# A post-norm decoder layer: the entry of the experts reordered, the residual added by TensorE, the last statistics read from PSUM

## The chip, the cores and the metric

One Trainium2 chip, all 8 NeuronCores, each with its own two of the 16 sequences and no traffic between them. The time is that of the slowest core in device microseconds, lower is better.

## What is computed

Three sublayers on x (16 x 128 x 256, f32), each added to x and followed by a LayerNorm without weights: self-attention (32 query heads on 8 key heads of width 8), a cross-attention block in rounded fp8 (16 heads of width 128, in pairs), and a mixture of experts. The change lies where the second sublayer ends, in the third, and in the last norm:

```
x = layernorm(x + xattn(x, ctx))                 # cat = fp8(clip(attn / smooth)); cat @ wproj * scale
logits = x @ gate_w.T                            # 32 experts; rw = softmax, top 4 of sigmoid, w normalised
a = silu(x @ Wg[e]) * (x @ Wu[e]) * cw.T         # 32 experts of 96, and 16 chunks of 128, scaled by 0.05
x = layernorm(x + a @ Wd)
```

## The kernel before

A core holds its two batches as `xres` (128 tokens on partitions, 2 x 256). Stage A is the self-attention, L the norms and roundings, B the cross-attention, C the experts. Each engine runs one program written out by hand; semaphores connect them, and the order within an engine is the order of the calls. `Chain.link` makes VectorE wait for its own last instruction. The eight PSUM banks are assigned by hand.

Stage B runs 16 halves (`HALVES`); two make a unit (`UNITS` = 8), which ends in an output product. For the last half: probabilities are scaled on GpSimd (L863), turned on TensorE (`turn_p`, L1137), kept by ScalarE (`keep_p`, L940), weighted (`weigh`, L1144, which waits for that copy), scaled on VectorE (`scaled`, L997), rounded (`fp8_magic`, L644 to 646: clip, mask, scale; `rounding_adds`, L1009; `rounding_ends`, L1012), multiplied by wproj (`out_product`, L1159), and added into `xres` (`add_out`, L1017). The last unit does this in two half products, s = 0 and 1; `at_end` hooks let stage C begin between them.

Stage C's entry, per batch b: `bn_stats` (L1384), `Norm.moments` (aggregate, L173), `Norm.root` on GpSimd (`veps` L168, power L170), `Norm.apply` (L177), `turn_x` on TensorE (L1481), the high part x_h on ScalarE (L1334), the low part x_l on VectorE (L1395), six products for the logits (L1489 to 1491). Batch 0 goes through it between the two half products, batch 1 after the last. Then `route` on VectorE (L1412 to 1442) makes the weights of the experts, with `gate(0)` and `gate(1)` inside it; TensorE turns them (`turn_weights`, L1498) and ScalarE keeps them (cwT, L1357).

The 40 tiles of weights (384 KB each) are loaded by SyncE into 8 buffers. Each is split in two terms: high by ScalarE (`split`, L1323), low by GpSimd (`split_low`, L1307) or, for the first `AHEAD` = 3 tiles, by VectorE (`first_low`, L1391). `up(t)` on TensorE is 12 products (L1513 to 1515) into a G and a U bank; ScalarE takes the silu of G (L1350), VectorE multiplies by U (`gate`, L1404). `weights(d)` (L1522) spreads the routing weights, VectorE multiplies (`hidden`, L1455), ScalarE takes the high part (`hidden_high`, L1361), VectorE the low one (L1457), and `down(d)` (L1530 to 1532, six products) adds into the two output banks. `hidden_after` sets how far d lags behind t: 3 steps for t < 8, 2 for t < 12, then 1; so two hidden parts fall into steps 8 and 12, and `weights` of the second waits for the first's L1455. For t < 13 (`early`) `up(t)` stands ahead of the hidden work, later behind it. The tail: add `xres` and the output bank (L1469), statistics (L1470), aggregate, root, apply, store.

Of the kernel before, what the change touches and what calls it, by code (L numbers as in the profile page):

```python
# [633 lines left out]
UNITS = PAIRS * NB  # L634
# [148 lines left out]
def stage_b(nc, a, sem, sb, banks, xres, ident, e, a_done):  # L783
# [3 lines left out]
    HALVES = 2 * UNITS  # L787
# [193 lines left out]
    def vector(dve, meanwhile, then, at_end):  # L981
# [75 lines left out]
        scaled(HALVES - 2)  # L1057
        sums(HALVES - 1)
        add_out(UNITS - 2)
        for s in range(2):  # L1060
            if s == 1:
                at_end(dve, 0)
                scaled(HALVES - 1)
            rounding_begins(UNITS - 1, s)
            rounding_adds(UNITS - 1, s)
            rounding_ends(UNITS - 1, s)
        at_end(dve, 1)
        add_out(UNITS - 1)

    def tensor(pe, meanwhile, at_end):  # L1070
# [133 lines left out]
        pe.wait_ge(y_used, UNITS - 2)  # L1204
        out_product(UNITS - 2)
        turn_p(HALVES - 1)
        pe.wait_ge(y_used, UNITS - 1)
        out_product(UNITS - 1, range(1))
        weigh(HALVES - 1)
        at_end(pe)  # L1210
        out_product(UNITS - 1, range(1, 2))

    s = Stage()
# [6 lines left out]
TILES = E_TILES + NCH * CH // P  # L1220
CHUNK_SCALE = 0.05
WTILE = 2 * KC * P + D
RAWS, SPLITS, AHEAD = 8, 8, 3
GATED = 4


# [15 lines left out]

def stage_c(nc, a, sem, sb, banks, xres, stats, ident, norm, e, a_done, B):

    bank_x, bank_l, bank_w = (banks[0], banks[3]), banks[1], banks[2]
    bank_hid = banks[2]
    part = lambda d: slice(d % 2 * NT, (d % 2 + 1) * NT)
    bank_out, bank_c, bank_g, bank_u = banks[0:2], banks[3], banks[4:6], banks[6:8]
# [7 lines left out]
    x_normed, x_turned, x_high, x_low = sem("c_normed"), sem("c_turned"), sem("c_x_high"), sem("c_x_low")  # L1256
    logit_ready, max_ready, exp_ready, stack_ready = (sem("c_" + n) for n in ("logit_ready", "max_ready", "exp_ready", "stack_ready"))
    cwT_ready, cwT_kept = sem("cwT_ready"), sem("cwT_kept")
    w_first = sem("e_w_first")
    w_high, w_ready, tile_done, sum_ready = sem("e_w_high"), sem("e_w_ready"), sem("e_tile_done"), sem("e_sum_ready")  # L1260
    g_ready, u_ready, c_ready = sem("g_ready"), sem("u_ready"), sem("c_ready")
    silu_ready, gated_ready, hid_ready, h_high, h_low = (sem(n) for n in ("silu_ready", "gated_ready", "hid_ready", "h_high", "h_low"))
# [4 lines left out]
    FIRST = 2 * NB  # L1267

    def w_split(eng, t):
        if t < AHEAD:  # L1270
            eng.wait_ge(w_first, t + 1)
        else:
            eng.wait_ge(w_ready, t - AHEAD + 1)
# [27 lines left out]
    def gpsimd(pool):  # L1301
        def split_low(t):
            k = t % SPLITS
            pool.wait_ge(w_high, t + 1)
            if t >= SPLITS:
                pool.wait_ge(tile_done, t - SPLITS + 1)
            pool.tensor_tensor(w_l[k][:], e.raw[t % RAWS][:], w_h[k][:].bitcast(F32), ALU.subtract).then_inc(w_ready, 1)  # L1307

        for b in range(NB):
            norm.root(pool, b, FIRST + b)  # L1310
        for t in range(AHEAD, TILES):
            split_low(t)
        for b in range(NB):
            norm.root(pool, b, FIRST + NB + b)
# [16 lines left out]
    def scalar(act):  # L1331
        def split_x(b):
            act.wait_ge(x_turned, b + 1)
            act.activation(e.x_h[:, :, own(b)], bank_x[b % 2][:, 0:D].rearrange("p (c t) -> p c t", c=KC), ACT.Copy).then_inc(x_high, 1)  # L1334

        split_x(0)
        for t in range(2, AHEAD):
            split(act, t)
        for b in range(1, NB):
            split_x(b)  # L1340
        act.wait_ge(max_ready, 1)
        for b in range(NB):
            act.activation(route_psum["prob"][:, b, :], e.small["logit"][:, b, :], ACT.Exp, bias=e.negmax[:, b:b + 1],
                           accum_out=e.rowsum[:, b:b + 1])
        act.activation(route_psum["key"], e.small["logit"][:], ACT.Exp, scale=-1.0).then_inc(exp_ready, 1)
        def up(t):
            act.wait_ge(g_ready, t + 1)
            if t >= 2:
                act.wait_ge(gated_ready, t - 1)
            act.activation(sg[t % 2][:], bank_g[t % 2][:, 0:NT], ACT.Silu).then_inc(silu_ready, 1)  # L1350
            if t + AHEAD < TILES:
                split(act, t + AHEAD)

        def hidden_high(d):
            if d == 0:
                act.wait_ge(cwT_ready, 1)
                act.activation(e.cwT[:], bank_w[:, 0:NT], ACT.Copy).then_inc(cwT_kept, 1)  # L1357
            act.wait_ge(hid_ready, d + 1)
            if d >= 2:
                act.wait_ge(tile_done, d - 1)  # L1360
            act.activation(hid_h[d % 2][:], bank_hid[:, part(d)], ACT.Copy).then_inc(h_high, 1)  # L1361

        for t in range(STEPS):
            if early[t]:
                up(t)
            for d in hidden_in[t]:
                hidden_high(d)
            if not early[t] and t < TILES:
                up(t)

    chains = {}

    def enter(dve, b, part):

        (enter_norm, enter_low)[part](dve, b)

    def enter_norm(dve, b):
        link = chains.setdefault("dve", Chain(dve, c_dve)).link
        x = xres[:, b, :]
        if b == 0:  # L1380
            dve.wait_ge(gate_high, 1)
            dve.tensor_tensor(e.gate_l[:], e.gate[:], e.gate_h[:].bitcast(F32), ALU.subtract).then_inc(gate_low, 1)
        dve.wait_ge(B.added, UNITS - NB + b + 1)
        link(dve.bn_stats(stats[:, b, :], x))  # L1384
        norm.moments(dve, stats, b)
        first_low(dve, b)
        norm.apply(dve, x, x, b, FIRST + b).then_inc(x_normed, 1)

    def first_low(dve, t):
        dve.wait_ge(w_high, t + 1)  # L1390
        dve.tensor_tensor(w_l[t][:], e.raw[t][:], w_h[t][:].bitcast(F32), ALU.subtract).then_inc(w_first, 1)  # L1391

    def enter_low(dve, b):
        dve.wait_ge(x_high, b + 1)
        dve.tensor_tensor(e.x_l[:, :, own(b)], bank_x[b % 2][:, 0:D].rearrange("p (c t) -> p c t", c=KC),  # L1395
                          e.x_h[:, :, own(b)].bitcast(F32), ALU.subtract).then_inc(x_low, 1)

    def vector(dve):
# [7 lines left out]
        def route():  # L1406
# [23 lines left out]
            gate(0)  # L1430
# [4 lines left out]
            gate(1)  # L1435
            link(dve.tensor_tensor(prob, prob, ap_bcast(rowsum[:], 2, NE), ALU.mult))

            high = e.cw_stack[:, :, :, 0, :]
# [4 lines left out]
                                     op0=ALU.mult, op1=ALU.subtract).then_inc(stack_ready, 1)  # L1443

        for b in range(1, NB):
            enter_norm(dve, b)
            if b == NB - 1:
                for t in range(NB, AHEAD):
                    first_low(dve, t)
            enter_low(dve, b)  # L1450
        route()
        def hidden(d):
# [41 lines left out]
    def tensor(pe):  # L1494
# [8 lines left out]
        def up(t):  # L1503
            k, p = t % SPLITS, t % 2
            w_split(pe, t)
            if t >= 2:
                pe.wait_ge(silu_ready, t - 1)
            for m, (bank, ready) in enumerate(((bank_g[p], g_ready), (bank_u[p], u_ready))):
                if m == 1 and t >= 2:
                    pe.wait_ge(gated_ready, t - 1)  # L1510
                for c in range(KC):
                    col = slice((m * KC + c) * P, (m * KC + c + 1) * P)
                    pe.matmul(bank[:, 0:NT], w_h[k][:, col], e.x_h[:, c, :], start=(c == 0), stop=False)  # L1513
                    pe.matmul(bank[:, 0:NT], w_l[k][:, col], e.x_h[:, c, :], start=False, stop=False)  # L1514
                    mm = pe.matmul(bank[:, 0:NT], w_h[k][:, col], e.x_l[:, c, :], start=False, stop=(c == KC - 1))  # L1515
                mm.then_inc(ready, 1)
# [7 lines left out]
        def down(t):  # L1524
# [124 lines left out]
```

## Time and profile before

| | us |
|---|---|
| median of 2 runs (288.26 to 289.03) | 288.65 |
| the profiled execution | 288.29 |
| its span on core 5, the slowest (others 284.9 to 286.4) | 286.4 |
| busy in the span: TensorE, VectorE, ScalarE, GpSimd | 242.0, 188.5, 190.0, 162.2 |
| chain that ended last: TensorE, ScalarE, VectorE, GpSimd | 50%, 21%, 16%, 7% |

The times in rows count from the start of the span. PE is TensorE, PEld its weight load, DVE VectorE, ACT ScalarE, POOL GpSimd. Stages A, L and B fill the span to about 178 us, the experts from there on. "[idle before <-releaser]" gives how long the engine had stood still ahead of a row and whose instruction ended that.

### The profile page before, as it was taken

The numbers are of one execution on the slowest core, as the hardware profiler recorded it, in microseconds if no ns is written. First come the engines' busy times: TensorE is split into PE (matmuls) and PEld (weight loads), VectorE is DVE, ScalarE is ACT, GpSimd is POOL, SyncE is SP. The second block draws the span as 40 slices with busy tenths as digits, with TensorE's granted clock in tenths as the row PEclk, the third lists the DMA queues.
The fourth block names the chain that finished last, engine by engine and source line by source line (L and its number), as shares of the span: only waits on it lengthen the run. The fifth ranks groups of instructions, "written<-read, shape, count | busy, mean of one in ns | idle before, by whom it ended". The sixth has DMA issues, their size and how long they took to land.

```text
span 286.4 us, 5077 instructions; the slowest of 8 cores (284.9 to 286.4 us)
## 1 busy us (share of the span) xinstructions
PE 242.0 (84%) x1624; PEld 207.7 (73%) x1624; DVE 188.5 (66%) x563; ACT 190.0 (66%) x537; POOL 162.2 (57%) x199
## 2 busy tenths in 40 slices
PE   2788988768898998989997657599898999999991
PEld 1466555657677877868785534489898999999991
DVE  0669775889565768687778687475545555555554
ACT  1189984249899899988989651286654656666520
POOL 3077002543757885785757211169674988887822
PEclk9989999999999999999999995589999999999997
DMA  4540900291004999605004001327743566650001
GB/s 105 134 143 26 262 10 0 72 268 30 0 5 115 283 329 358 232 13 73 2 0 73 2 1 56 110 61 213 177 149 119 161 172 174 195 181 5 2 0 37
DMA packets 11147, 31.13 MB, mean 109 GB/s; under 512 B 2545, under 2 KB 4338, under 8 KB 10482
## 3 DMA queue, kind: packets, MB, share of 16 engines
q1 hardware_dynamic: 9280, 19.53, 23.5%
q0 software_dynamic: 1296, 11.01, 13.8%
q10 hardware_dynamic: 546, 0.27, 0.5%
q8 instruction: 13, 0.21, 0.3%
q14 instruction: 12, 0.10, 0.1%
HBM read 32.65 MB, written 0.26 MB: 115 GB/s over the span
## 4 chain that ended last, share of the span: by engine, by line
PE 50%; ACT 21%; DVE 16%; POOL 7%; issue 4%; DMA 1%; POOLq 0%; ACTq 0%; DVEq 0%
PE bank L1513 7%; PE bank L1515 7%; PE bank L1514 7%; ACT sb_probs L269 4%; PE bank L1144 3%; ACT sb_normed L910 3%; PE bank L1530 3%; PE bank L1532 3%; PE bank L1531 3%; ACT sb_b_probs L934 2%; POOL sb_b_nrstd L855 2%; ACT sb_pT_h L276 2%; PE bank L1522 2%; PE bank L1159 2%; ACT sb_normed L914 2%
## 5 line engine op out<-in xcount | busy, mean ns | idle before, releaser
L1307 POOL TENSOR_TENSOR sb_e_wl<-sb_e_raw,sb_e_wh 128x768 fp32r<-128x768 f32 x37 | 68.6, 1861 | 24.1 <-ACT sb_e_wh L1323 24.1
L1513 PE MATMUL bank<-sb_x_h,sb_e_wh 128*128 128x256 f32 x160 | 45.7, 286 | 0.0
L1514 PE MATMUL bank<-sb_x_h,sb_e_wl 128*128 128x256 f32 x160 | 45.3, 283 | 0.0
L1515 PE MATMUL bank<-sb_x_l,sb_e_wh 128*128 128x256 f32 x160 | 45.3, 283 | 0.0
L1361 ACT ACTIVATE sb_e_hid_h<-bank 128x256 fp32r<-128x256 f32 x40 | 15.4, 385 | 33.4 <-DVE bank L1455 31.1
L1323 ACT ACTIVATE sb_e_wh<-sb_e_raw 128x768 fp32r<-128x768 f32 x40 | 33.7, 844 | 0.0
L1513 PEld LDWEIGHTS bank<-sb_x_h,sb_e_wh 128*128 128x128 f32 x160 | 30.9, 193 | 0.1
L1514 PEld LDWEIGHTS bank<-sb_x_h,sb_e_wl 128*128 128x128 f32 x160 | 30.8, 192 | 0.0
L1515 PEld LDWEIGHTS bank<-sb_x_l,sb_e_wh 128*128 128x128 f32 x160 | 30.7, 192 | 0.0
L1457 DVE TENSOR_TENSOR sb_e_hid_l<-bank,sb_e_hid_h 128x256 fp32r<-128x256 f32 x40 | 17.0, 425 | 19.5 <-ACT sb_e_hid_h L1361 19.5
L863 POOL TENSOR_TENSOR sb_b_probs<-sb_b_probs,sb_b_precip 128x256 f32<-128x256 f32 x32 | 19.8, 639 | 16.8 <-DVE sb_b_precip L992 16.8
L934 ACT ACTIVATE sb_b_probs<-bank,sb_b_negmax 128x128 f32<-128x128 f32 x64 | 23.0, 391 | 7.7 <-DVE sb_b_negmax L987 7.7
L971 DVE BATCH_NORM_STATS2 sb_b_st<-bank 128x6 f32<-128x128 f32 x96 | 21.7, 285 | 9.0 <-PE bank L1083 5.7
L168 POOL TENSOR_SCALAR sb_ln_veps<-sb_ln_mv 128x1 f32<-128x1 f32 x8 | 3.0, 379 | 42.0 <-DVE sb_ln_mv L173 41.8
L910 ACT ACTIVATE sb_normed<-bank,sb_b_nbias,sb_b_nrstd 128x128 f32<-128x128 f32 x64 | 24.3, 478 | 1.4 <-POOL sb_b_nbias L856 1.4
L1455 DVE TENSOR_TENSOR bank<-sb_e_gated,bank 128x256 f32<-128x256 f32 x40 | 17.1, 428 | 11.5 <-PE bank L1522 11.5
L1082 PE MATMUL bank<-sb_w,sb_xq_h 128*128 128x512 f32 (+1 forms) x64 | 21.9, 359 | 3.2 <-DVE sb_xq_l L770 3.2
L1530 PE MATMUL bank<-sb_e_wh,sb_e_hid_h 128*128 128x256 f32 x80 | 22.8, 286 | 0.8 <-DVE sb_e_hid_l L1457 0.8
L855 POOL TENSOR_TENSOR sb_b_nrstd<-sb_b_nvar,sb_b_minus_half 128x6 f32<-128x6 f32 x16 | 22.4, 1399 | 1.3
L1404 DVE TENSOR_TENSOR sb_e_gated<-sb_e_sg,bank 128x256 f32<-128x256 f32 x40 | 16.8, 421 | 8.9 <-PE bank L1515 6.2
L1532 PE MATMUL bank<-sb_e_wh,sb_e_hid_l 128*128 128x256 f32 x80 | 22.7, 283 | 0.0
L1531 PE MATMUL bank<-sb_e_wl,sb_e_hid_h 128*128 128x256 f32 x80 | 22.6, 282 | 0.0
(197 smaller groups left out, 677.0 us busy)
## 6 DMA issues: line engine op xcount, KB each, us to landing
sb_e_raw<-w_tiles SPq DMA_DIRECT2D x40, 384.0 KB, 3.4
sb_w<-w_pairs POOLq DMA_DIRECT2D x4, 1536.0 KB, 9.3
sb_sel<-sel POOLq DMA_DIRECT2D x1, 2560.0 KB, 13.4
sb_wc_raw<-wc_pairs SPq DMA_DIRECT2D x4, 512.0 KB, 5.1
sb_wp<-wproj_pairs POOLq DMA_DIRECT2D x4, 512.0 KB, 8.8
sb_xT<-xT SPq DMA_DIRECT2D x1, 256.0 KB, 4.4
sb_w_o<-w_oT SPq DMA_DIRECT2D x1, 256.0 KB, 4.6
sb_xres<-x SPq DMA_DIRECT2D x1, 256.0 KB, 6.4
```

The costliest lines, as they stand in the source:

```text
L855: link(pool.tensor_tensor(nrstd[:, s], nvar[:, s], e.minus_half[:], ALU.pow))
L910: ins = act.activation(normed[:, s, i, :], bank_q[s][:, i * XD:(i + 1) * XD], ACT.Identity, bias=nbias[:, s, i:i + 1], scale=nrstd[:, s, i ...
L934: ins = act.activation(probs[:, s, i, :], bank_s[s][:, i * P:(i + 1) * P], ACT.Exp, bias=negmax[:, s, i:i + 1], accum_out=psum_[:, s, i:i ...
L1082: pe.matmul(out, e.x_h[:, b, kind, c, :], w8[gp % 2][:, c, cols], start=(c == 0), stop=False)
L1307: pool.tensor_tensor(w_l[k][:], e.raw[t % RAWS][:], w_h[k][:].bitcast(F32), ALU.subtract).then_inc(w_ready, 1)
L1323: act.activation(w_h[k][:], e.raw[t % RAWS][:], ACT.Copy).then_inc(w_high, 1)
L1513: pe.matmul(bank[:, 0:NT], w_h[k][:, col], e.x_h[:, c, :], start=(c == 0), stop=False)
L1514: pe.matmul(bank[:, 0:NT], w_l[k][:, col], e.x_h[:, c, :], start=False, stop=False)
L1515: mm = pe.matmul(bank[:, 0:NT], w_h[k][:, col], e.x_l[:, c, :], start=False, stop=(c == KC - 1))
L1530: pe.matmul(out, hid_h[p][:, own(b)], wd_h, start=(t == 0), stop=False)
L1531: pe.matmul(out, hid_h[p][:, own(b)], wd_l, start=False, stop=False)
L1532: mm = pe.matmul(out, hid_l[p][:, own(b)], wd_h, start=False, stop=(t == TILES - 1))
```

## The change

Stage B's end: `weigh` of the last half and `turn_x(0)` go ahead of the first half product on TensorE. On VectorE, batch 0's statistics come ahead of the first rounding, its norm inside it, gate_l and x_l at the end; `scaled` of the last half follows the whole first rounding. Low parts: `first_low` is gone; GpSimd makes tile 0's when batch 0 is normed, the others when batch 1 is. ScalarE splits tiles 2 to 5 (not only 2) ahead of the routing, and for the later ones the split stands behind `hidden_high`. TensorE multiplies `xres` by the identity into the output banks (`keep_x`), and `down` accumulates onto that; the logits go to bank 7, so the second tile's U product waits for `max_ready`. The last statistics and norm read the output banks. Three gates stand in `route`.

```
         add_out(UNITS - 2)
-        for s in range(2):
-            if s == 1:
-                at_end(dve, 0)
-                scaled(HALVES - 1)
-            rounding_begins(UNITS - 1, s)
-            rounding_adds(UNITS - 1, s)
-            rounding_ends(UNITS - 1, s)
+        at_end(dve, 0)
+        rounding_begins(UNITS - 1, 0)
         at_end(dve, 1)
+        rounding_adds(UNITS - 1, 0)
+        rounding_ends(UNITS - 1, 0)
+        scaled(HALVES - 1)
+        rounding_begins(UNITS - 1, 1)
+        rounding_adds(UNITS - 1, 1)
+        rounding_ends(UNITS - 1, 1)
+        at_end(dve, 2)
         add_out(UNITS - 1)
...
         turn_p(HALVES - 1)
+        weigh(HALVES - 1)
+        at_end(pe)
         pe.wait_ge(y_used, UNITS - 1)
         out_product(UNITS - 1, range(1))
-        weigh(HALVES - 1)
-        at_end(pe)
         out_product(UNITS - 1, range(1, 2))
...
-    bank_x, bank_l, bank_w = (banks[0], banks[3]), banks[1], banks[2]
+    bank_x, bank_l, bank_w = (banks[0], banks[3]), banks[7], banks[2]
...
-        for b in range(NB):
+        norm.root(pool, 0, FIRST)
+        pool.wait_ge(x_normed, 1)
+        split_low(0)
+        for b in range(1, NB):
             norm.root(pool, b, FIRST + b)
-        for t in range(AHEAD, TILES):
+        pool.wait_ge(x_normed, NB)
+        for t in range(1, TILES):
             split_low(t)
...
-        for t in range(2, AHEAD):
+        for t in range(2, FIRST_SPLITS):
             split(act, t)
...
             act.activation(sg[t % 2][:], bank_g[t % 2][:, 0:NT], ACT.Silu).then_inc(silu_ready, 1)
-            if t + AHEAD < TILES:
+
+        def split_ahead(t):
+            if FIRST_SPLITS <= t + AHEAD < TILES:
                 split(act, t + AHEAD)
...
-        (enter_norm, enter_low)[part](dve, b)
+        (enter_moments, enter_norm, enter_low)[part](dve, b)
...
-            link(dve.tensor_tensor(x, x, bank_out[b][:, 0:D], ALU.add))
-            link(dve.bn_stats(stats[:, b, :], x))
+            link(dve.bn_stats(stats[:, b, :], bank_out[b][:, 0:D]))
             norm.moments(dve, stats, b)
...
-            norm.apply(dve, x, x, b, FIRST + NB + b).then_inc(normed, 1)
+            norm.apply(dve, x, bank_out[b][:, 0:D], b, FIRST + NB + b).then_inc(normed, 1)
...
+                if m == 1 and t == 1:
+                    pe.wait_ge(max_ready, 1)
...
-                pe.matmul(out, hid_h[p][:, own(b)], wd_h, start=(t == 0), stop=False)
+                pe.matmul(out, hid_h[p][:, own(b)], wd_h, start=False, stop=False)
...
+        def keep_x(b):
+            pe.matmul(bank_out[b][:, 0:D], ident[:], xres[:, b, :], start=True, stop=False)
+
         logits(pe, 0)
+        keep_x(0)
         for b in range(1, NB):
             turn_x(pe, b)
+            keep_x(b)
             logits(pe, b)
```

## Rows read from the trace of the kernel before

**Rows 1.** Windows: core 5, busy us of each engine, granted clock (PEclk), DMA share.

```profile
170.00:171.00 1.00, 0.45 (x3) 0.20 (x2) 0.93 (x3) 0.56 (x2) 0.14 (x1) 0.88 0.00 0
...
187.00:188.00 1.00, 1.00 (x8) 1.00 (x7) 0.90 (x7) 0.99 (x3) 0.00 (x0) 0.59 0.00 0
...
220.00:280.00 60.00, 59.40 (x501) 59.20 (x500) 34.40 (x82) 35.16 (x78) 44.66 (x24) 1.00 0.37 106
```

**Rows 2.** Timeline of VectorE, entry: start, length, engine, line, operation, shapes, idle before.

```profile
169.12 0.55 DVE L644 TENSOR_SCALAR sb_b_y<-sb_b_y 128x512 bf16<-128x512 bf16 x1
...
174.39 0.69 DVE L997 TENSOR_TENSOR sb_b_y<-bank,sb_smooth_r 128x512 bf16<-128x512 f32 x1
...
175.12 0.29 DVE L644 TENSOR_SCALAR sb_b_y<-sb_b_y 128x512 bf16<-128x512 bf16 x1
...
178.12 0.49 DVE L1017 SCALAR_TENSOR_TENSOR sb_xres<-bank,sb_out_scale,sb_xres 128x256 f32<-128x256 f32 x1 [0.80 <-PE bank L1159]
...
179.10 0.18 DVE L173 BATCH_NORM_AGGREGATE sb_ln_mv<-sb_stats 128x2 f32<-128x6 f32 x1
...
179.20 0.93 DVE L1391 TENSOR_TENSOR sb_e_wl<-sb_e_raw,sb_e_wh 128x768 fp32r<-128x768 f32 x1
...
180.89 0.41 DVE L177 TENSOR_SCALAR sb_xres<-sb_xres,sb_ln_mv,sb_ln_rstd 128x256 f32<-128x256 f32 x1 [0.76 <-POOL sb_ln_rstd L170]
```

**Rows 3.** Timeline of TensorE, entry.

```profile
172.44 1.91 PE L1144 MATMUL bank<-sb_b_pT,sb_vv 128*128 128x256 f32 x4
...
181.36 0.69 PE L1481 MATMUL bank<-sb_ident,sb_xres 128*128 128x128 f32 x2 [2.18 <-DVE sb_xres L177]
...
183.07 0.36 PE L1489 MATMUL bank<-sb_gate_h,sb_x_h 128*128 128x32 f32 x1 [1.02 <-DVE sb_x_l L1395]
...
184.34 0.56 PE L1513 MATMUL bank<-sb_x_h,sb_e_wh 128*128 128x256 f32 x1
```

**Rows 4.** Timeline of ScalarE, entry.

```profile
170.67 0.60 ACT L940 ACTIVATE sb_b_pT<-bank 128x512 f32<-128x512 f32 x1 [0.44 <-PE bank L1137]
```

**Rows 5.** Part 5 of the page: groups; busy us, mean ns, idle before.

```profile
L1307 POOL TENSOR_TENSOR sb_e_wl<-sb_e_raw,sb_e_wh 128x768 fp32r<-128x768 f32 x37 | 68.6, 1861 | 24.1 <-ACT sb_e_wh L1323 24.1
```

**Rows 6.** Timeline of GpSimd, entry.

```profile
168.91 1.23 POOL L863 TENSOR_TENSOR sb_b_probs<-sb_b_probs,sb_b_precip 128x256 f32<-128x256 f32 x2 [5.02 <-DVE sb_b_precip L992]
...
179.37 0.83 POOL L168 TENSOR_SCALAR sb_ln_veps<-sb_ln_mv 128x1 f32<-128x1 f32 x1 [5.55 <-DVE sb_ln_mv L173]
```

**Rows 7.** Timeline of VectorE and GpSimd, tail.

```profile
280.82 0.42 DVE L1469 TENSOR_TENSOR sb_xres<-sb_xres,bank 128x256 f32<-128x256 f32 x1 [0.72 <-PE bank L1532]
...
281.74 0.18 DVE L173 BATCH_NORM_AGGREGATE sb_ln_mv<-sb_stats 128x2 f32<-128x6 f32 x1
...
282.01 0.22 POOL L168 TENSOR_SCALAR sb_ln_veps<-sb_ln_mv 128x1 f32<-128x1 f32 x1 [8.42 <-DVE sb_ln_mv L173]
...
282.92 0.44 DVE L177 TENSOR_SCALAR sb_xres<-sb_xres,sb_ln_mv,sb_ln_rstd 128x256 f32<-128x256 f32 x1
...
283.89 0.41 DVE L177 TENSOR_SCALAR sb_xres<-sb_xres,sb_ln_mv,sb_ln_rstd 128x256 f32<-128x256 f32 x1 [0.53 <-POOL sb_ln_rstd L170]
```

**Rows 8.** Timeline of all engines, end of the routing.

```profile
191.16 0.21 DVE L1442 SCALAR_TENSOR_TENSOR sb_cw_stack<-bank,sb_cw_stack 128x64 f32<-128x64 f32 x1
...
191.83 0.38 PE L1498 MATMUL bank<-sb_ident,sb_cw_stack 128*128 128x128 f32 x2
```

**Rows 9.** Timeline of all engines, inside the experts.

```profile
198.58 0.39 ACT L1350 ACTIVATE sb_e_sg<-bank 128x256 f32<-128x256 f32 x1 [0.29 <-PE bank L1515]
...
198.86 0.84 ACT L1323 ACTIVATE sb_e_wh<-sb_e_raw 128x768 fp32r<-128x768 f32 x1
...
199.36 0.42 DVE L1404 TENSOR_TENSOR sb_e_gated<-sb_e_sg,bank 128x256 f32<-128x256 f32 x1 [0.61 <-PE bank L1515]
...
200.15 0.38 ACT L1361 ACTIVATE sb_e_hid_h<-bank 128x256 fp32r<-128x256 f32 x1 [0.45 <-DVE bank L1455]
...
204.66 0.39 PE L1522 MATMUL bank<-sb_cwT,sb_sel 128*128 128x256 f32 x1 [0.80 <-DVE bank L1455]
```

More of the change, by code:

```diff
@@ L1222 @@
 WTILE = 2 * KC * P + D
-RAWS, SPLITS, AHEAD = 8, 8, 3
+RAWS, SPLITS, AHEAD, FIRST_SPLITS = 8, 8, 3, 6
 GATED = 4
@@ L1258, in stage_c @@
     cwT_ready, cwT_kept = sem("cwT_ready"), sem("cwT_kept")
-    w_first = sem("e_w_first")
     w_high, w_ready, tile_done, sum_ready = sem("e_w_high"), sem("e_w_ready"), sem("e_tile_done"), sem("e_sum_ready")
@@ L1269, in w_split @@
     def w_split(eng, t):
[L1270 to L1273, printed above, removed]
+        eng.wait_ge(w_ready, t + 1)
     def sync(sp):
@@ L1369, in scalar, with enter_moments, enter_low @@
                 up(t)
+            split_ahead(t)
     chains = {}
     def enter(dve, b, part):
-        (enter_norm, enter_low)[part](dve, b)
+        (enter_moments, enter_norm, enter_low)[part](dve, b)
+    def enter_moments(dve, b):
+        link = chains.setdefault("dve", Chain(dve, c_dve)).link
+        dve.wait_ge(B.added, UNITS - NB + b + 1)
+        link(dve.bn_stats(stats[:, b, :], xres[:, b, :]))
+        norm.moments(dve, stats, b)
     def enter_norm(dve, b):
-        link = chains.setdefault("dve", Chain(dve, c_dve)).link
         x = xres[:, b, :]
+        norm.apply(dve, x, x, b, FIRST + b).then_inc(x_normed, 1)
+    def enter_low(dve, b):
         if b == 0:
@@ L1382, in enter_norm @@
             dve.tensor_tensor(e.gate_l[:], e.gate[:], e.gate_h[:].bitcast(F32), ALU.subtract).then_inc(gate_low, 1)
-        dve.wait_ge(B.added, UNITS - NB + b + 1)
-        link(dve.bn_stats(stats[:, b, :], x))
[L1385 to L1393, printed above, removed]
         dve.wait_ge(x_high, b + 1)
@@ L1422, in route @@
             dve.tensor_tensor(above, key, ap_bcast(fourth, 2, NE), ALU.is_gt)
+            gate(0)
             link(dve.tensor_tensor(equal[:], key, ap_bcast(fourth, 2, NE), ALU.is_equal))
@@ L1429, in route @@
             link(dve.scalar_tensor_tensor(out=equal[:], in0=count, scalar=float(TOP), in1=equal[:], op0=ALU.is_le, op1=ALU.mult))
-            gate(0)
+            gate(1)
             link(dve.tensor_tensor(picked[:], above, equal[:], ALU.add))
@@ L1434, in route @@
             link(dve.reciprocal(rowsum[:], rowsum[:]))
-            gate(1)
+            gate(2)
             link(dve.tensor_tensor(prob, prob, ap_bcast(rowsum[:], 2, NE), ALU.mult))
@@ L1445, in vector @@
         for b in range(1, NB):
+            enter_moments(dve, b)
             enter_norm(dve, b)
-            if b == NB - 1:
-                for t in range(NB, AHEAD):
-                    first_low(dve, t)
             enter_low(dve, b)
@@ L1459, in vector @@
         for t in range(STEPS):
-            if early[t] and t >= 2:
+            if early[t] and t >= 3:
                 gate(t)
@@ L1468, in vector @@
             dve.wait_ge(sum_ready, b + 1)
-            link(dve.tensor_tensor(x, x, bank_out[b][:, 0:D], ALU.add))
-            link(dve.bn_stats(stats[:, b, :], x))
+            link(dve.bn_stats(stats[:, b, :], bank_out[b][:, 0:D]))
             norm.moments(dve, stats, b)
```

## The prediction

> **What bounds the kernel now.** I read the cores first: core 5 has the longest span, 286.4 us, and the others lie within 1.5 us of it. The profiled execution took 288.29 us, so 1.9 us lie around the span; the median of the two runs shown is 288.65 us, 0.36 above it. Then the stages by window: from 220 to 280 us TensorE is busy 59.40 of 60 us at full granted clock, so the tiles of the experts are bound by TensorE and no reordering of other engines shortens them [rows 1]. What the change can move is the entry into that stage, the few steps in which TensorE waits inside it, and the tail behind its last matmul. So I read the entry on three engines in order of time.
>
> The entry is one chain. The second half's weighted sum ends and `scaled` starts at 174.39; its rounding ends in the last half product and the add into the residual at 178.12, 3.73 us later [rows 2]. From there, for batch 1: statistics, aggregate at 179.10, root on GpSimd, norm at 180.89 [rows 2], turning on TensorE at 181.36, logits at 183.07, first tile at 184.34 [rows 3]: 6.22 us. TensorE idles 2.18 us before the turning and 1.02 us before the logits [rows 3].
>
> **Part 1: weighted sum ahead of the output product.** Before, `weigh` of the last half stands behind the first half product, begins at 172.44 and ends at 174.35 (1.91 us) [rows 3]. Now it needs only the kept probabilities, whose copy on ScalarE runs from 170.67 for 0.60 [rows 4], so it starts at 171.3. The granted clock has fallen by then (0.88 in the slice from 170 to 171) [rows 1], so it keeps its low-clock length, some 1.8, and ends near 173.1. TensorE alone would let `scaled` start 1.24 us earlier. That is one end of this term.
>
> **Part 2: what VectorE does meanwhile.** The new order is statistics of batch 0, first rounding (three instructions), norm of batch 0, add, subtract, `scaled`. The new thing is GpSimd: as soon as batch 0 is normed it starts the low part of tile 0, which VectorE did before. On GpSimd such an instruction takes 1.86 us [rows 5]; on VectorE it took 0.93 [rows 2]. The rows show that the two engines exclude each other on some instructions. The two products of probabilities run on GpSimd from 168.91 for 1.23 [rows 6], so they end at 169.53 and 170.15; VectorE's 512-wide rounding step that started at 169.12 took 0.55, to 169.67, and its like at 175.12, with GpSimd idle, took 0.29 [rows 2]. The other way round: the one-element `veps` takes 0.83 from 179.37 and ends at 180.20 [rows 6], when VectorE's low part (179.20 plus 0.93) has ended; in the tail the same instruction takes 0.22 [rows 7]. I work it out: the products leave GpSimd at 170.15; aggregate is done by 169.9; `veps` and the power interleave with the rounding steps, the root is there at about 171.3, norm 171.4 to 171.8 (0.41). The add (TensorTensor, 0.42) goes first, to 172.15, and keeps GpSimd out; GpSimd, waiting, then takes 1.86 less some hundredths, to 174.0; the subtract, which also has two inputs in SBUF, waits for that and ends at 174.0 + 0.27 = 174.27. `scaled` follows at 174.2, not at 173.15. From there the 3.73 us stay. So the term is 174.2 - 174.39 = -0.19 us; its ends are -1.24 (no blocking) and +0.2 (GpSimd first, both blocked). I take -0.19, since two rows show blocking and only the length of the blocker is new.
>
> The Trainium skill, page "SBUF — State Buffer", section "Who interferes with whom", says that a VectorE instruction with two SBUF inputs and a GpSimd one that reads SBUF lock each other out for the whole instruction; the row at 179.37, which ends 0.07 us behind VectorE's low part, agrees. By this rule the term is -0.19; by a rule in which the loser is only slowed by half a microsecond or so, as in the row at 169.12, it would be about -0.9. It also says that an instruction with at most one SBUF input is left alone, by which the routing, whose operands lie mostly in PSUM, wouldn't suffer from the low parts that now run beside it.
>
> **Part 3: no low part ahead of batch 1's norm.** With GpSimd not locked out, aggregate to norm takes what it takes in the tail, 282.92 - 281.74 = 1.18 us, with `veps` 0.27 behind the aggregate and 0.22 long, instead of 180.89 - 179.10 = 1.79 [rows 2, 7]. -0.61. Bounds 0 and -0.61. The queue of GpSimd is clear then (tile 0's low part ended at 174). The low parts of tiles 1, 2, 3 follow batch 1's norm (180.1 to 180.5 now) at 1.86 each and are there at 182.4, 184.3 and 186.2; the first tile starts at 183.5, tile 1 some 2.5 us behind it at the low clock, tile 3 at 189 or so. Hidden, by 3 us and more.
>
> **Part 4: residual into the output banks.** Two more 256-column products in plain f32. The nearest row is `weigh`: four such records in 1.91 us at the low clock, 0.48 each [rows 3]; at most twice that. The first lies in the 2.18 us hole, the second in the 1.02 us hole while x_h and x_l are made [rows 3]. Cost 0; up to +0.2 if it outlasts the hole. Logits in another bank, and the wait for `max_ready` before the second tile's U product: that maximum is made 0.7 us behind the logits, the product comes 3.8 us behind. Cost 0.
>
> **Part 5: routing.** A third `gate` (0.34 of issue) now stands ahead of the stack's end, and the first waits 0.16 for its silu. Before, the stack ended at 191.37 and TensorE turned the weights at 191.83, 0.46 later [rows 8]. Now the stack comes 0.5 later against the first tile: +0.1 on TensorE; ScalarE, free of the split that lay ahead of the copy of cwT before, gives that back. 0, bounds -0.1 and +0.3. If the granted clock rises earlier (here at about 187.8: 0.59 in that slice [rows 1]), tiles 0 to 3 end earlier and TensorE waits for the stack: no gain.
>
> **Part 6: ScalarE's split behind the hidden copy.** For the first 13 steps the split no longer lies in the wait for VectorE but after it. The round is now: gate to hidden copy 0.79 (199.36 to 200.15), the copy 0.28 and the split 0.74 until the next instruction can start (ScalarE starts one some 0.10 before the last has ended, as from 198.58 plus 0.39 to 198.86), silu 0.39 and 0.03 to the gate: 2.23 us [rows 9]. TensorE's step is 19 products of 59.40 / 501 = 0.1186 us, 2.25 us [rows 1]. A tie: nothing accumulates. But step 3's split pushes silu 4 back by 0.75, and 0.29 of it stays until step 8, where two hidden parts come at once and TensorE waits 0.80 for VectorE [rows 9]. That wait grows by 0.30. After it ScalarE catches up. +0.30; bounds 0 and, if the round is 0.1 longer than worked out, +0.9. The later splits still leave their low part about 0.9 us before its tile.
>
> **Part 7: tail.** The add of 0.42 before each statistics goes. The add of batch 0 starts at 280.82, and without it the first aggregate comes 0.46 earlier, so `veps` at 281.55 instead of 282.01; GpSimd, 0.22 and a power of some 0.57 for each, then serves batch 1 directly behind batch 0, and the second norm starts at 283.36 instead of 283.89 [rows 7]. -0.53 (bounds -0.3 and -0.9). The norm from PSUM costs the same: VectorE's instructions of 256 columns take 0.42 from either.
>
> **Sum.** -0.19 - 0.61 + 0 + 0 + 0.30 - 0.53 = -1.03 us: 287.26 profiled, and on the median 288.65 - 1.03 = 287.6 us.
>
> **Rivals.** (1) The lock does not bite: the subtract and `scaled` slip in ahead of GpSimd's low part. Then -1.24 in place of -0.19: 286.6. For it: at 175 to 177 nothing is blocked. Against: the rows at 169.12 and 179.37. (2) The round of part 6 is longer than TensorE's step by 0.1 us: it accumulates to both double steps, +0.9 in place of +0.3: 288.2. For it: the tie has no slack. Against: each term is a start-to-start distance of a row. (3) Slower: the granted clock. If it rises early, TensorE is done with tile 3 about 0.9 us early and idles some 1.4 us around the turned weights; should the clock fall to 1.2 GHz there, dense products must first bring it back. The stretch from 183.07 to the rise at 187.8 cost 4.7 us at half rate, 2.1 us of work lost on the second occasion: 287.6 + 2.1 = 289.7. It decides once that idle time is enough. Against: a wait of 0.80 us at 203.9 cost no clock; for: the clock fell at about 170.8 after a stretch in which TensorE worked less than half of the time. (4) The change does nothing: the chain's new order is refilled by waits and the tail is paid back: 288.65.
>
> **How the numbers follow.** Forecast 0.55, rival 1 0.20, rival 2 0.10, rival 3 0.07, rival 4 0.08. The time is the forecast's, 287.6. Low end 286.1: rival 1 with 0.5 for scatter (the two runs differ by 0.8). High end 288.9: rivals 2 and 4 and the same scatter, leaving out rival 3. A change of under 2% (5.8 us) is about what a measurement of this kernel can't tell from none; no case reaches it: faster 0.02, same 0.96, slower 0.02.
>
> **What would show it.** In the profile after: `weigh` starts within 0.1 us of the probabilities' copy; a low part of 1.8 us on GpSimd near 172 and, beside it, a subtract on VectorE far over 0.42 (1.5 or more); `scaled` about 0.2 earlier, not 1.2; `veps` of batch 1 near 0.22; first tile 0.8 us earlier; a wait near 1.1 before the second weights product at step 8; last norm 0.5 earlier against the last matmul. A subtract of 0.42, or a first tile 1.8 us earlier, makes the lock step wrong; a first tile later than 184.3 makes the whole entry wrong.

## The result and the profile after

Changed kernel: 287.78 us (median of 27 executions, 287.08 to 289.10), before 288.90 (26 executions); ratio 0.9969, 95% interval 0.9958 to 0.9981. By the ratio that is 0.9 us less (0.5 to 1.2). Forecast was 287.6 from a before of 288.65, a fall of 1.03. Ratios here leave out executions in which one die's granted clock was lower throughout (of the versions with filled holes below those were 11 of 23, so their ratios rest on two to four executions each, e6 has one and no ratio, and of e7's profile I read the six cores at the usual clock). For these versions the distances in the profile are the better witness.

The cores run at different offsets, so I measure distances inside each core's timeline. A: from the end of the last product of probabilities on GpSimd (L863) to the start of the last `scaled`; B: from there to the first tile; C: to the turning of the routing weights; D: to the end of the last product; E: to the start of the last norm. A single figure stands for all eight cores within 0.06 us.

| us, over the 8 cores | A | B | C | D | E |
|---|---|---|---|---|---|
| before | 4.25 | 9.95 (9.52 on three) | 7.44 to 7.73 | 89.3 | 2.75 |
| changed | 3.66 to 3.69 | 9.33 (8.91 on three) | 7.69 to 8.73 | 89.46 | 2.17 |
| forecast of the difference | -0.19 | -0.61 | 0 | +0.30 | -0.53 |

The slowest core now is core 3, span 285.7 us. Timeline of VectorE in its entry (beside [rows 2]):

```profile
171.37 0.41 DVE L177 TENSOR_SCALAR sb_xres<-sb_xres,sb_ln_mv,sb_ln_rstd 128x256 f32<-128x256 f32 x1 [0.21 <-POOL sb_ln_rstd L170]
171.70 0.42 DVE L1009 TENSOR_TENSOR sb_b_total<-sb_b_y,sb_b_magic 128x512 bf16<-128x512 bf16 x1
172.15 1.95 DVE L1012 TENSOR_TENSOR sb_b_catq<-sb_b_total,sb_b_magic 128x512 bf16<-128x512 bf16 x1
174.02 0.68 DVE L997 TENSOR_TENSOR sb_b_y<-bank,sb_smooth_r 128x512 bf16<-128x512 f32 x1
...
177.31 0.49 DVE L1017 SCALAR_TENSOR_TENSOR sb_xres<-bank,sb_out_scale,sb_xres 128x256 f32<-128x256 f32 x1 [0.23 <-PE bank L1161]
...
178.29 0.18 DVE L173 BATCH_NORM_AGGREGATE sb_ln_mv<-sb_stats 128x2 f32<-128x6 f32 x1
179.47 0.41 DVE L177 TENSOR_SCALAR sb_xres<-sb_xres,sb_ln_mv,sb_ln_rstd 128x256 f32<-128x256 f32 x1 [1.00 <-POOL sb_ln_rstd L170]
181.08 0.42 DVE L1397 TENSOR_TENSOR sb_x_l<-bank,sb_x_h 128x256 fp32r<-128x256 f32 x1 [1.20 <-ACT sb_x_h L1336]
...
188.53 0.42 DVE L1406 TENSOR_TENSOR sb_e_gated<-sb_e_sg,bank 128x256 f32<-128x256 f32 x1 [0.76 <-PE bank L1517]
...
190.01 0.42 DVE L1406 TENSOR_TENSOR sb_e_gated<-sb_e_sg,bank 128x256 f32<-128x256 f32 x1 [0.20 <-PE bank L1517]
...
191.14 0.21 DVE L1445 SCALAR_TENSOR_TENSOR sb_cw_stack<-bank,sb_cw_stack 128x64 f32<-128x64 f32 x1
```

GpSimd beside it ([rows 6]):

```profile
171.86 1.95 POOL L1305 TENSOR_TENSOR sb_e_wl<-sb_e_raw,sb_e_wh 128x768 fp32r<-128x768 f32 x1 [0.60 <-DVE sb_xres L177]
178.56 0.22 POOL L168 TENSOR_SCALAR sb_ln_veps<-sb_ln_mv 128x1 f32<-128x1 f32 x1 [4.74 <-DVE sb_ln_mv L173]
...
179.97 9.07 POOL L1305 TENSOR_TENSOR sb_e_wl<-sb_e_raw,sb_e_wh 128x768 fp32r<-128x768 f32 x5 [0.53 <-DVE sb_xres L177]
```

The lock stands there in full: the add (171.70 to 172.12) goes first, GpSimd's low part is issued at 171.86 and ends at 173.81, and the subtract, issued at 172.15, ends at 174.10 after 1.95 us instead of 0.42. `scaled`, with one input in SBUF, follows. And `veps` has its 0.22 back: aggregate to norm 1.18 us, as worked out. Beside the five low parts from 179.97 on, VectorE's x_l at 181.08 keeps its 0.42: one of its inputs lies in PSUM.

TensorE ([rows 3, 8]) and the windows of the same core (columns as in [rows 1]):

```profile
171.53 2.07 PE L1146 MATMUL bank<-sb_b_pT,sb_vv 128*128 128x256 f32 x4 [0.69 <-ACT sb_b_pT L940]
...
181.65 0.37 PE L1489 MATMUL bank<-sb_gate_h,sb_x_h 128*128 128x32 f32 x1 [0.17 <-DVE sb_x_l L1397]
...
182.93 0.56 PE L1515 MATMUL bank<-sb_x_h,sb_e_wh 128*128 128x256 f32 x1
...
191.41 0.44 PE L1498 MATMUL bank<-sb_ident,sb_cw_stack 128*128 128x128 f32 x2
```

```profile
177.00:178.00 1.00, 1.00 (x10) 0.81 (x8) 0.73 (x3) 0.38 (x1) 0.00 (x0) 1.00 0.03 8
179.00:180.00 1.00, 0.06 (x1) 0.06 (x1) 0.41 (x1) 0.00 (x0) 0.47 (x2) 0.50 0.00 0
186.00:187.00 1.00, 1.00 (x7) 1.00 (x6) 0.89 (x4) 0.17 (x1) 1.00 (x1) 0.50 0.71 221
188.00:189.00 1.00, 1.00 (x8) 1.00 (x8) 0.47 (x2) 0.00 (x0) 1.00 (x1) 0.80 0.56 200
```

Here is where the gain stops. The first tile starts at 182.93, but the granted clock is at half until 188.4: 5.5 us, against 3.5 on the core shown of before, whose first tile started at 184.34. The tiles that start earlier are run at 1.2 GHz. C grows with that delay: over the cores of the changed kernel, a clock up 3.7, 4.2, 5.5 and 6.0 us behind the first tile goes with C = 7.69, 7.92, 8.48 and 8.73, some 0.45 us for each us of delay. Counted from the last product of probabilities instead, the clock rises 17.6 us behind that product before the change and 17.8 after it (means of the eight cores): the entry came forward by 1.2 us and the rise did not.

But the delay is not all of it. On cores of before whose clock rose 4.0 and 4.3 us behind the first tile, C is 7.55 and 7.65; on the changed kernel's cores at 4.2 and 4.3 it is 7.92 to 7.95. The rows show what stands between: the second and the third gate wait 0.76 and 0.20 us for tiles that TensorE makes at the low clock, the stack that comes behind them in the program ends at 191.35, and TensorE turns it at 191.41. It ends 8.4 us behind the first tile there and 7.6 to 8.7 over the cores, against 7.03 on every core of before. e10 below separates the two parts.

The tail ([rows 7]):

```profile
280.54 0.43 DVE L1470 BATCH_NORM_STATS2 sb_stats<-bank 128x6 f32<-128x256 f32 x1 [0.72 <-PE bank L1534]
...
281.28 0.22 POOL L168 TENSOR_SCALAR sb_ln_veps<-sb_ln_mv 128x1 f32<-128x1 f32 x1 [7.97 <-DVE sb_ln_mv L173]
...
283.03 0.54 DVE L177 TENSOR_SCALAR sb_xres<-bank,sb_ln_mv,sb_ln_rstd 128x256 f32<-128x256 f32 x1 [0.30 <-POOL sb_ln_rstd L170]
```

The last norm starts 0.58 us earlier behind the last product, but takes 0.54 from PSUM where it took 0.41 from SBUF: -0.45 net.

### The profile page after: what moved, and what is told of

The parts are those of the page before. It is cut to its first block, busy times and chain, and to the rows that moved or that the text cites. A ratio compares the mean times of both kernels' runs of the same rounds, so it can differ in the third digit from the quotient of the medians.

```text
span 285.7 us, 5086 instructions; the slowest of 8 cores (284.3 to 285.7 us)
## 1 busy us (share of the span) xinstructions
PE 245.3 (86%) x1628; PEld 210.4 (74%) x1628; DVE 186.6 (65%) x558; ACT 189.8 (66%) x537; POOL 166.7 (58%) x202
## 4 chain that ended last, share of the span: by engine, by line
PE 47%; ACT 21%; DVE 17%; POOL 7%; issue 5%; DMA 1%; POOLq 0%; ACTq 0%; DVEq 0%
PE bank L1515 6%; PE bank L1517 6%; PE bank L1516 6%; ACT sb_probs L269 4%; ACT sb_normed L910 3%; PE bank L1532 3%; PE bank L1146 3%; PE bank L1534 3%; PE bank L1533 3%; ACT sb_b_probs L934 2%; POOL sb_b_nrstd L855 2%; PE bank L1084 2%; DVE sb_b_catq L1012 2%; PE bank L1085 2%; ACT sb_normed L914 2%
## 5 line engine op out<-in xcount | busy, mean ns | idle before, releaser
L1305 POOL TENSOR_TENSOR sb_e_wl<-sb_e_raw,sb_e_wh 128x768 fp32r<-128x768 f32 x40 | 74.3, 1866 | 22.1 <-ACT sb_e_wh L1325 21.0
L863 POOL TENSOR_TENSOR sb_b_probs<-sb_b_probs,sb_b_precip 128x256 f32<-128x256 f32 x32 | 19.7, 637 | 16.8 <-DVE sb_b_precip L992 16.8
L1084 PE MATMUL bank<-sb_w,sb_xq_h 128*128 128x512 f32 (+1 forms) x64 | 22.8, 371 | 3.2 <-DVE sb_xq_l L770 3.1
L168 POOL TENSOR_SCALAR sb_ln_veps<-sb_ln_mv 128x1 f32<-128x1 f32 x8 | 1.9, 232 | 38.4 <-DVE sb_ln_mv L173 38.4
L1146 PE MATMUL bank<-sb_b_pT,sb_vv 128*128 128x256 f32 x64 | 18.5, 413 | 5.3 <-ACT sb_b_pT L940 5.3
```

Source lines behind the costliest of these rows:

```text
L1084: pe.matmul(out, e.x_h[:, b, kind, c, :], w8[gp % 2][:, c, cols], start=(c == 0), stop=False)
L1146: mm = pe.matmul(bank_s[s][:, g * XH * P:(g + 1) * XH * P], vv[h % 3][:, g, :], pT[:, s, g * XH:(g + 1) * XH, :].rearrange("p h t -> p (h ...
```

## Experiments

Each is the changed kernel with the edit shown, except where the kernel before is named. The distances A to E of all of them:

| us | A | B | C | D | E | ratio to before (95%) |
|---|---|---|---|---|---|---|
| e1, tile 0's low part late | 3.29 to 3.54 (2.46 on one) | 9.33 | 7.79 to 8.54 | 89.45 | 2.17 | 0.9949 (0.9933 to 0.9965) |
| e2, two holes filled | 3.67 | 8.04 to 8.99 | 7.57 to 7.58 | 89.44 | 2.17 | 0.9921 (0.9891 to 0.9952) |
| e3, old order of splits | 3.67 | 9.33 | 7.58 to 8.56 | 89.27 | 2.17 | 0.9962 (0.9945 to 0.9979) |
| e4, old tail | 3.68 | 9.33 | 7.58 to 8.51 | 89.45 | 2.74 | 0.9974 (0.9957 to 0.9990) |
| e5, before, low parts behind the norm | 4.25 | 9.33 | 7.51 to 7.97 | 89.3 | 2.75 | 0.9970 (0.9951 to 0.9988) |
| e6, four holes filled | 3.66 | 8.05 | 7.58 | 89.44, 90.6 on four | 2.17 | none |
| e7, e1 and e6 | 2.35 | 8.05 | 7.58 | 89.45 | 2.17 | 0.9855 (0.9826 to 0.9884) |
| e8, e7, old splits, two gates | 2.35 | 8.05 | 7.25 | 89.28 | 2.16 | 0.9829 (0.9803 to 0.9855) |
| e9, before, holes filled | 4.05 | 8.65 | 7.41 to 7.48 | 89.3 | 2.75 | 0.9941 (0.9919 to 0.9963) |
| e10, e8 without filling | 2.35, 3.30 to 3.54 | 9.33 | 7.60 to 7.97 | 89.3 | 2.17 | 0.9940 (0.9918 to 0.9961) |

(B is 8.91 on one or two cores of e1, e3, e4, e5 and e10, as on three of the changed kernel. A of e10 is 2.35 on three cores and 3.30 to 3.54 on five.)

**e1, the lock.**

```diff
-        norm.root(pool, 0, FIRST)
-        pool.wait_ge(x_normed, 1)
-        split_low(0)
-        for b in range(1, NB):
+        for b in range(NB):
             norm.root(pool, b, FIRST + b)
         pool.wait_ge(x_normed, NB)
-        for t in range(1, TILES):
+        for t in range(TILES):
```

> The changed kernel, but GpSimd makes the low part of tile 0 only when both batches are normed. Lock theory: the subtract of the first half product (1.95 us in the changed kernel) falls to 0.42 to 0.45, and scaled starts when weigh ends, some 3.1 us after the last product of probabilities instead of 3.68: the first tile comes 0.5 to 0.6 us earlier against that product; tile 0's low part ends about 1.1 us before it is needed. Rival (the subtract was long for another reason, such as waiting for the products on TensorE): it stays near 1.9 and scaled stays at 3.68. On the whole time the lock theory gives -0.6 us at most, and less if the granted clock rises at its own time and not with the first tile.

Timeline of VectorE, core 1 of e1:

```profile
172.74 0.42 DVE L1012 TENSOR_TENSOR sb_b_catq<-sb_b_total,sb_b_magic 128x512 bf16<-128x512 bf16 x1
174.48 0.69 DVE L997 TENSOR_TENSOR sb_b_y<-bank,sb_smooth_r 128x512 bf16<-128x512 f32 x1 [1.31 <-PE bank L1146]
```

The subtract is back at 0.42, and `scaled` now waits 1.31 us for `weigh`. The lock is shown. But A falls only by 0.13 to 0.4, less than expected, because `weigh` at the low clock, 2.07 us long, ends nearly as late as the lock did; on the one core whose clock was still high, `weigh` takes 1.24 and A is 2.46. Two bounds lay on top of each other.

**e2, the clock.**

```diff
         out_product(UNITS - 1, range(1))
+        keep_busy(T_QP, 6)
         out_product(UNITS - 1, range(1, 2))
...
         keep_x(0)
+        for _ in range(4):
+            pe.matmul(bank_g[0][:, 0:P], ident[:], ident[:], start=True, stop=True)
```

> The changed kernel, with six products of the identity between the two last half products and four behind the first residual product, in holes of TensorE (1.6 and 1.1 us). Clock theory: in the changed kernel the clock rises 3.9 to 6.2 us after the first tile's start (2.8 to 4.5 before) and so the weights are turned 7.7 to 8.7 us after it (7.4 to 7.7 before); with the holes filled the clock is up sooner, the turning comes at 7.5 to 7.7 on every core, and the whole time falls by 0.3 to 1.0 us. Rival (the routing with its third gate is longer by itself): the turning stays at 7.7 or later even on cores whose clock is up at the first tile, and the time does not move.

Core 3 of e2, the window of its first tile (columns as in [rows 1]) and then TensorE:

```profile
182.00:183.00 1.00, 1.00 (x10) 1.00 (x10) 0.30 (x2) 0.00 (x0) 1.00 (x2) 1.00 0.00 0
```

```profile
182.47 0.36 PE L1516 MATMUL bank<-sb_x_h,sb_e_wh 128*128 128x256 f32 x1
...
190.06 0.44 PE L1499 MATMUL bank<-sb_ident,sb_cw_stack 128*128 128x128 f32 x2 [1.14 <-DVE sb_cw_stack L1446]
```

C is 7.57 to 7.58 on all eight cores, whatever the start, and the ratio falls from 0.9969 to 0.9921. On seven of them the first tile itself already runs at 2.4 GHz. So C was long because TensorE was slow; with the clock up, TensorE waits 1.14 us for the stack, which ends at 7.53, and the routing sets C. The gain, about 1.4 us by the ratios, is over the 0.3 to 1.0 expected, because B fell too: by up to 1.3 us, as the entry's own products ran at the higher clock.

**e3 and e4, the splits and the tail.**

```diff
             act.activation(sg[t % 2][:], bank_g[t % 2][:, 0:NT], ACT.Silu).then_inc(silu_ready, 1)
-
-        def split_ahead(t):
             if FIRST_SPLITS <= t + AHEAD < TILES:
                 split(act, t + AHEAD)
...
-            split_ahead(t)
```

> The changed kernel with ScalarE's later splits back in front of the hidden copy. Theory of part 6: the wait before the second weights product of step 8 falls from 1.0 to 0.8, and from the turned weights to the last product it takes 89.2 to 89.3 us instead of 89.46: -0.2 us. Rival (the extra 0.16 comes from elsewhere, for instance from GpSimd's earlier low parts): 89.46 stays.

Waits of TensorE from 190 to 225 us (us in total, times, longest), the changed kernel and then e3:

```profile
PE bank L1524 <- DVE bank L1456: 1.8, 2, 1.0
```

```profile
PE bank L1521 <- DVE bank L1453: 1.6, 2, 0.8
```

D falls from 89.46 to 89.27 and the longest wait from 1.0 to 0.8: the split behind the hidden copy costs 0.19 us, at step 8. The total moves too little to tell by the ratio.

e4 takes `keep_x` out and puts `tensor_tensor(x, x, bank_out[b][:, 0:D], ALU.add)` back ahead of the last statistics.

> The changed kernel without the residual products on TensorE and with the residual added by VectorE in the tail, as before. Theory: last norm 2.75 us after the last product instead of 2.17, +0.58 us in all, and the entry does not move (9.33 or 8.91 us from scaled to the first tile). Rival (the residual products cost time in the entry): the entry is shorter by 0.1 to 0.3 without them, and the whole time rises by only 0.3 to 0.5.

E is 2.74 again and B stays at 9.33: the residual products cost the entry nothing.

**e5, one part alone in the kernel before.**

```diff
-        first_low(dve, b)
+        if b == 0:
+            first_low(dve, b)
         norm.apply(dve, x, x, b, FIRST + b).then_inc(x_normed, 1)
...
+            enter_low(dve, b)
             if b == NB - 1:
-                for t in range(NB, AHEAD):
+                for t in range(1, AHEAD):
                     first_low(dve, t)
-            enter_low(dve, b)
```

> The kernel before, with one part of the change alone: VectorE's low parts of tiles 1 and 2 stand behind batch 1's norm and x_l, no longer ahead of them. Port theory: GpSimd's veps of batch 1 takes 0.22 us instead of 0.83 and the first tile comes 9.33 us (or 8.91 where the clock is high in the half product) after scaled, instead of 9.95 (9.52). The weights are turned no earlier by all of that: the low parts now end some 0.2 us behind the last logit, and the clock may rise at its own time, so the whole time falls by 0 to 0.6 us. Rival (veps was long because of something in GpSimd itself): 0.83 stays, 9.95 stays.

GpSimd on core 2 of e5, batch 0 and then batch 1:

```profile
172.27 0.85 POOL L168 TENSOR_SCALAR sb_ln_veps<-sb_ln_mv 128x1 f32<-128x1 f32 x1 [2.17 <-DVE sb_ln_mv L173]
...
179.33 0.22 POOL L168 TENSOR_SCALAR sb_ln_veps<-sb_ln_mv 128x1 f32<-128x1 f32 x1 [5.54 <-DVE sb_ln_mv L173]
```

Batch 0 keeps VectorE's low part beside `veps` and takes 0.85, batch 1 lost it and takes 0.22. This edit of a few lines has as good a ratio as the whole change.

**e6 and e7, both bounds at once.** e6 adds to the fillings of e2 (5 instead of 6) seven ahead of the last `turn_p` and two behind it; e7 is e6 with the edit of e1.

> The changed kernel with products of the identity in all four holes of TensorE in the entry (7 before the last turning, 2 behind it, 5 between the half products, 4 behind the first residual product), GpSimd's low part of tile 0 left where the change has it. If both theories hold (clock, and lock), weigh takes 1.0 to 1.2 us instead of 2.07 but scaled stays at 3.65 to 3.69 us after the last product of probabilities, since the lock sets it; then 8.0 to 8.9 to the first tile and 7.57 to the turning. Rival (weigh sets scaled in the changed kernel too): scaled comes at 2.5 to 2.8. Whole time: ratio 0.990 to 0.993.

> As the run with all four holes filled, and GpSimd's low part of tile 0 only when both batches are normed. With neither the lock nor a slow weigh, scaled comes 2.3 to 2.6 us after the last product of probabilities, the first tile 8.0 to 8.9 after that, the turning 7.57 behind it: 1.1 us under the run with the low part early. If one of the two theories is wrong, it gains less than 0.5 over it.

VectorE on core 1 of e6 and on core 1 of e7:

```profile
171.06 1.95 DVE L1012 TENSOR_TENSOR sb_b_catq<-sb_b_total,sb_b_magic 128x512 bf16<-128x512 bf16 x1
```

```profile
173.03 0.42 DVE L1012 TENSOR_TENSOR sb_b_catq<-sb_b_total,sb_b_magic 128x512 bf16<-128x512 bf16 x1
173.57 0.69 DVE L997 TENSOR_TENSOR sb_b_y<-bank,sb_smooth_r 128x512 bf16<-128x512 f32 x1
```

With the clock high `weigh` takes 1.13 us, and A stays at 3.66 while the lock is there and falls to 2.35 once it is gone: 1.3 us, where 1.1 was expected. e6 also showed the third rival. Windows of its core 1:

```profile
186.00:188.00 2.00, 1.41 (x12) 1.20 (x11) 1.83 (x9) 0.39 (x1) 1.96 (x2) 1.00 0.60 197
188.00:190.00 2.00, 0.98 (x6) 0.74 (x7) 0.83 (x5) 0.38 (x1) 0.00 (x0) 1.00 0.83 221
190.00:192.00 2.00, 2.00 (x13) 2.00 (x12) 0.87 (x3) 1.39 (x3) 0.38 (x1) 0.61 0.43 150
192.00:194.00 2.00, 2.00 (x12) 2.00 (x11) 1.12 (x3) 1.12 (x2) 1.54 (x2) 0.54 0.00 0
```

TensorE was done with four tiles early and stood still 1.14 and 0.47 us around the turned weights. Behind that the clock was low from 190.4 to 193.8, and D is 90.6 on four cores instead of 89.44: 1.1 us, where the rival had priced 2.1. The two waits alone don't decide it: core 5 of e6 and seven cores of e2 have the same two, of 1.1 to 1.2 and 0.5 us, and their clock stayed up (D 89.38 to 89.47). What made the four cores differ is not shown. In the changed kernel TensorE has no such waits, since there the clock comes up too late for it to be early.

**e8, the best version.** e7 with the splits of e3, and `gate(2)` out of `route` (`early[t] and t >= 2`).

> As the last, with ScalarE's splits in front of the hidden copy again and two gates in the routing instead of three. The turning is bound by the routing once the clock is high: without the third gate it comes 7.2 to 7.3 us after the first tile instead of 7.57, and the rest takes 89.28 instead of 89.45: -0.5 us more. Rival (with the clock high something else sets the turning): 7.57 stays and only 0.17 is gained.

C is 7.25 and D 89.28, as expected; all eight spans lie between 280.2 and 281.5 us, and the ratio is 0.983. The third gate costs 0.33 us once the clock is high (the order of the splits leaves C alone: e3 still has 7.58 on its core whose clock rose soonest).

**e9 and e10.** e9 fills the holes of the kernel before (7, 2, 5, 6 and 3 products at five places); e10 is e8 without any filling.

> The kernel before, with products of the identity in its holes (7 ahead of the last turning, 2 behind it, 5 and 6 between the half products and the turnings of x, 3 ahead of the last logits). Theory: the clock's share can be had without the change. Scaled stays at 4.2 to 4.3 us after the last product of probabilities, since VectorE reaches it only behind batch 0's norm, which its own low part delays; from there to the first tile 8.6 to 8.8 us instead of 9.95; the weights are turned at 7.0 to 7.2 instead of 7.44 to 7.73. In all -1.5 to -1.8 us, ratio 0.993 to 0.995. Rival (weigh sets scaled before the change): scaled comes at 3.0 to 3.4 and the ratio is 0.990.

> The changed kernel with the low part of tile 0 late, ScalarE's splits in front of the hidden copy and two gates in the routing, and no filling products. Scaled 3.3 to 3.55 after the last product of probabilities, 9.33 (8.91) to the first tile, the turning 7.6 to 8.4 behind it wherever the clock rises late, since TensorE and not the routing sets it then, and 89.28 for the rest. Ratio 0.993 to 0.995 against before. Rival (the third gate costs time even while the clock is low): 0.992 or less.

e9: the ratio of 0.9941 and B of 8.65 are as expected, and A is 4.05 where 4.2 to 4.3 was. C was missed: 7.41 to 7.48, not 7.0 to 7.2. The U product of TensorE's third tile waits there for the first gate in the routing, which stands 4.36 us behind the first tile; timeline of core 3 of e9:

```profile
187.53 0.42 DVE L1407 TENSOR_TENSOR sb_e_gated<-sb_e_sg,bank 128x256 f32<-128x256 f32 x1
...
188.00 0.39 PE L1516 MATMUL bank<-sb_x_h,sb_e_wh 128*128 128x256 f32 x1 [0.52 <-DVE sb_e_gated L1407]
```

So the change's earlier first gate is worth something once the clock is high; e8 has it 3.26 us behind the first tile and reaches 7.25.

e10: the ratio, 0.994, is inside what was expected. Its rival, that the third gate costs time at the low clock too, can't be settled by that ratio, but the distances settle it. Core 7 of e1 (three gates) and core 4 of e10 (two) both see the clock rise 4.97 us behind the first tile. VectorE and TensorE on core 7 of e1, whose first tile starts at 182.00:

```profile
188.86 0.42 DVE L1403 TENSOR_TENSOR sb_e_gated<-sb_e_sg,bank 128x256 f32<-128x256 f32 x1
...
189.99 0.21 DVE L1442 SCALAR_TENSOR_TENSOR sb_cw_stack<-bank,sb_cw_stack 128x64 f32<-128x64 f32 x1
...
190.26 0.44 PE L1495 MATMUL bank<-sb_ident,sb_cw_stack 128*128 128x128 f32 x2
```

And on core 4 of e10, whose first tile starts at 181.92:

```profile
189.47 0.21 DVE L1438 SCALAR_TENSOR_TENSOR sb_cw_stack<-bank,sb_cw_stack 128x64 f32<-128x64 f32 x1
...
189.89 0.38 PE L1491 MATMUL bank<-sb_ident,sb_cw_stack 128*128 128x128 f32 x2
```

C is 8.26 with three gates and 7.97 with two; core 5 of e5, with the kernel before's two gates and the same 4.97, has 7.97 as well. The old order of splits, in which e10 also differs from e1, is not the reason: e3 has three gates and 8.24 at 4.95. On both cores the second gate had waited 0.6 us for its tile, so the stack was late already, and the third gate puts it off further: it ends 8.20 us behind the first tile instead of 7.76. With two gates TensorE's own products set C, with three the stack does. So the third gate costs 0.29 us at the low clock, and what is left of C there follows the clock alike in the kernel before, in e5 and in e10.

## Why the prediction came out as it did

The total is right (-1.03 forecast, -0.9 measured), and in part by luck: A fell by 0.38 us more than forecast and C rose by 0.69 where nothing was forecast, and the first error takes back half of the second.

- Parts 1 and 2 (A): the mechanism, the lock with the add ahead and the subtract behind the low part, is as forecast; e1 and e7 show it. The size was -0.57 instead of -0.19. The root was ready 0.2 us sooner, and GpSimd was done 1.69 us after the add instead of 1.85. The term's end of -1.24 took 1.8 us for `weigh`; it took 2.07, and e1 measured -0.7 to -1.0 without the lock.
- Part 3 (B): -0.61 forecast, -0.61 on cores of either clock. e5 shows it alone.
- Part 4: 0, shown by e4. It was close: the second residual product took 1.06 us, where the part allowed 0.96, and ended at 181.48, with the logits at 181.65.
- Part 5 (C): the step that failed. Mean C is 7.54 before and 8.23 after, +0.69 us, and the bound of +0.3 did not hold. Two things were wrong. The forecast looked only at a clock that rises earlier, for which it said "no gain"; against the first tile it rose later, 4.9 us behind it on average instead of 3.5, and the entry's earlier start was paid back in tiles at half clock (e2 shows it). And the third gate, priced at +0.1 and given back by ScalarE, stands ahead of a stack that the gates' waits for tiles at the low clock have made late: 0.3 us by the comparison of e1 and e10, so that some 0.4 of the 0.69 is left for the clock. That the stack comes 0.5 later, at 7.53 behind the first tile, holds only where the clock is up in time, as in e2; in the changed kernel it came 0.6 to 1.7 later.
- Part 6 (D): +0.30 forecast, +0.16 measured (e3: 0.19). Only the size was off; the wait grew from 0.8 to 1.0.
- Part 7 (E): start of the last norm -0.58 for -0.53. That the norm costs the same from PSUM was wrong: +0.13. Net -0.45. The 0.42 of the forecast was right for the statistics, 0.43 from PSUM, but not for this instruction; e4, which takes the norm from SBUF again, has 0.41. The Trainium skill, "VectorE: DVE Perf Modes", section "The perf-mode tier table", has f32 `tensor_scalar` at twice the rate from SBUF only, and the rows agree. From that page's times for 2048 f32 elements (2.293 us at the single rate, 1.227 at the double) I estimate 0.13 us more for 256.
- Sum of the measured distances: -0.57 - 0.61 + 0.69 + 0.16 - 0.45 = -0.78.
- Rivals: (1) refuted by the row of 1.95; (2) didn't happen; (3) not in the changed kernel, but on four cores of e6, at 1.1 us (its 2.1 was also too little for its own 4.7 us at half rate, which is 2.35); (4) refuted.

What stays open: why the clock's rise doesn't follow the first tile. The runs show only that filled holes bring it up; when it rises behind the first tile differs from core to core of the changed kernel by 2.3 us.

## What to carry to other kernels

When a stage starts at the low clock, part of an earlier start can be paid back: here the entry came 1.2 us sooner and C took 0.69 of it, some 0.4 by the clock and 0.3 by the third gate. Look up when the granted clock rises in each core, and measure a reordering with the holes of TensorE filled too, to see what it is worth. Compare versions on cores whose clock rose at the same distance: only so did the cost of the third gate come out at the low clock. Two bounds can lie within half a microsecond of each other (here the lock and the slow weighted sum, 0.1 to 0.4 us apart); undoing one gave no more than that on seven of eight cores until the other was gone as well, and then 1.3 us. A low part on GpSimd held up a VectorE instruction with two inputs in SBUF for its whole length, and left one with an input in PSUM alone, so put it beside the latter.

## What the runs showed that I had not expected

- A 512-wide subtract of VectorE took 1.95 us beside one instruction of GpSimd, 0.42 without: the loser waited for all of it, though the blocker was over four times as long.
- The tiles ran their first 3.7 to 6.0 us at 1.2 GHz in the changed kernel, 2.7 to 4.4 before, though TensorE had less idle time ahead of them.
- A third gate inside the routing cost 0.29 us at the low clock and 0.33 at the high one: the stack stood behind it, and with it the turning.
- The clock can fall inside an otherwise dense stage: on four cores of e6 it fell 0.3 to 1.0 us behind the second of two waits, 1.14 and 0.47 us long, and 1.1 us were lost; on eight cores of e2 and e6 the same waits cost no clock, nor did a wait of 0.8 or 1.0 us at step 8 in any version.
